# One load queue, a later tanh and a constant-fed warm-up in a fused gated cross-attention block

## The edit

SyncE's queue now issues every load, in a new order: the first layout of the context of pair 0 (`c_sb`) follows x 0 and 1, the second (`ctxT`) follows x 2 and 3, the small tensors follow the context of pair 1, and `w2` goes ahead of the second layout of pair 3. ScalarE begins with its table load, and the tanh of the gates stands behind the first two sigmoids. The tiles `warm` and `ones` are gone, with the two VectorE fills and two waits on TensorE; in their place stand constants that exist at the start of every program, read as broadcasts. There are eleven warm-up products of ones instead of nine of zeros.

```diff
--- before.py
+++ after.py
@@ -41,7 +41,7 @@
 ):
 
 
-    WARM_UPS = 9
+    WARM_UPS = 11
     PR = 3
     NH = 4
 
@@ -60,9 +60,7 @@
         small_sb = sb("small_sb", [P, SMALL])
 
         ident = sb("ident", [P, P])
-        ones = sb("ones", [P, P])
         neg_half = sb("neg_half", [P, 2])
-        warm = sb("warm", [P, 512], BF16)
 
         stats1 = sb("stats1", [P, B, 6])
         mv1 = sb("mv1", [P, B, 2])
@@ -104,6 +102,8 @@
         z_ps = [banks[4], banks[5]]
         o_ps = [banks[6], banks[7]]
         mean_ps = banks[7]
+        ones = nc.const_aps.tensor(1.0, [P, P], F32)
+        warm = nc.const_aps.tensor(1.0, [P, 512], BF16)
 
         b1_of = [small_sb[:, j:j + 1] for j in range(FC)]
         gates = small_sb[:, FC:FC + 2]
@@ -115,8 +115,7 @@
         ct_in = [sem(f"ct_in{i}") for i in range(PAIRS)]
         w_in = [sem("w1_in"), sem("w2_in")]
         small_in = sem("small_in")
-        warm_zero, ident_zero, ident_one, half_ready, ones_ready = (
-            sem("warm_zero"), sem("ident_zero"), sem("ident_one"), sem("half_ready"), sem("ones_ready"))
+        ident_zero, ident_one, half_ready = sem("ident_zero"), sem("ident_one"), sem("half_ready")
         stats1_done, mv1_done, var1_done, rstd1_done, q_done = (
             sem("stats1_done"), sem("mv1_done"), sem("var1_done"), sem("rstd1_done"), sem("q_done"))
         scores_done, probs_done, pv_done, tg_done, x1_done = (
@@ -153,17 +152,20 @@
 
             load_x(0, 0, 1)
             load_x(1, 1, 2)
+            load_c(0)
             load_x(2, 2, 4)
+            load_ct(0)
             load_c(1)
             load_ct(1)
+            sp.dma_start(small_sb[:, :], small).then_inc(small_in, 16)
             sp.dma_start(w1_sb[:, :, :, :], w1).then_inc(w_in[0], 16)
             load_x(3, 4, 6)
             load_c(2)
             load_ct(2)
             load_x(4, 6, 8)
             load_c(3)
+            sp.dma_start(w2_sb[:, :, :], w2).then_inc(w_in[1], 16)
             load_ct(3)
-            sp.dma_start(w2_sb[:, :, :], w2).then_inc(w_in[1], 16)
             for b in range(B):
                 sp.wait_ge(out_done, b + 1)
                 sp.dma_start(out[:, b, :], out_sb[:, b, :]).then_inc(stored, 16)
@@ -236,9 +238,6 @@
 
         @block.scalar
         def _(act_e):
-            act_e.dma_start(c_sb[:, 0:2, :], ctx[:, 0:2, :]).then_inc(c_in[0], 16)
-            act_e.dma_start(ctxT[:, 0:2, :, :], ctx_t[:, 0:2, :, :]).then_inc(ct_in[0], 16)
-            act_e.dma_start(small_sb[:, :], small).then_inc(small_in, 16)
             nc.scalar.preload_act_table(ACT.Sigmoid)
 
             def sigmoid(b):
@@ -277,10 +276,10 @@
                 act_e.wait_ge(act_done, u + 1)
                 nc.scalar.activation(act_hi[:, u, :], h_ps[u % NH][:, :], ACT.Copy).then_inc(hi_scalar, 1)
 
+            sigmoid(0)
+            sigmoid(1)
             act_e.wait_ge(small_in, 16)
             nc.scalar.activation(tg[:, :], gates, ACT.Tanh).then_inc(tg_done, 1)
-            sigmoid(0)
-            sigmoid(1)
             sigmoid(2)
             abs_sum(0, 0)
             sigmoid(3)
@@ -319,9 +318,6 @@
 
         @block.vector
         def _(dve):
-            nc.vector.memset(warm[:, :], 0.0).then_inc(warm_zero, 1)
-            nc.vector.memset(ones[:, :], 1.0).then_inc(ones_ready, 1)
-
             def stats_x(b):
                 dve.wait_ge(x_in[x_of[b]], 16)
                 nc.vector.bn_stats(stats1[:, b, :], x_sb[:, b, :]).then_inc(stats1_done, 1)
@@ -496,7 +492,7 @@
                 pe.wait_ge(abs_done[i], 2)
                 if i == 1:
                     pe.wait_ge(sum_done, 1)
-                mm = nc.tensor.matmul(mean_ps[:, 0:2], ones[:, :], row_abs[:, i, :], start=True, stop=True)
+                mm = nc.tensor.matmul(mean_ps[:, 0:2], ones, row_abs[:, i, :], start=True, stop=True)
                 mm.then_inc(mean_done, 1)
 
             def up(u):
@@ -532,11 +528,9 @@
                                               start=(j == 0 and n == 0), stop=(j == FC - 1 and n == 1))
                 mm.then_inc(o_done, 1)
 
-            pe.wait_ge(warm_zero, 1)
             for _ in range(WARM_UPS):
-                nc.tensor.matmul(o_ps[1][:, :], warm[:, 0:P], warm[:, :], start=True, stop=True)
+                nc.tensor.matmul(o_ps[1][:, :], warm[:, 0:P], warm, start=True, stop=True)
             pe.wait_ge(ident_one, 1)
-            pe.wait_ge(ones_ready, 1)
             scores(0)
             scores(1)
             pv(0)
```

## The program it belongs to

```python
# x, ctx: (8, 128, 256); w1: (1024, 256); w2: (256, 1024); all float32
def xattn(Q, K, V):
    s = sigmoid(einsum('bdn,bdm->bnm', Q, K) / sqrt(128))
    return einsum('bvn,bnm->bvm', V, s)

def ffn(x, w1, b1, w2, b2):      # quant: clip(round(w / mean|w|), -1, 1)
    h = gelu(einsum('bsd,fd->bsf', x, quant(w1)) + b1)   # exact gelu
    return einsum('bsf,df->bsd', h, quant(w2)) + b2

x = x + tanh(g_xattn) * xattn(layernorm(x), ctx, ctx)
x = x + tanh(g_ffn) * ffn(layernorm(x), w1, b1, w2, b2)
```

## The kernel as it stood

| what | before |
|---|---|
| median of 2 runs | 65.52 us (64.56 to 66.48) |
| profiled execution, own time | 65.21 us |
| its span, first to last instruction | 63.4 us |
| mean granted TensorE clock | 0.973 |
| TensorE busy (matmul) | 53.7 us, 85% |
| VectorE busy | 42.7 us, 67% |
| ScalarE busy | 34.0 us, 54% |
| GpSimd busy | 23.6 us, 37% |
| read from HBM | 5.38 MB |
| chain that ended last | PE 40%, DVE 17%, DMA 15%, ACT 8%, POOL 6% |

### Its profile

How to read it: one execution, slowest core, us unless ns; L and a number is a source line. 1 busy time by engine, 2 the same in 40 slices (tenths; PEclk the granted TensorE clock), 3 DMA queues, 4 the chain that set the end, 5 groups by cost and what they waited for, 6 DMA issues and landing times.

```text
span 63.4 us, 1059 instructions
## 1 busy us (share of the span) xinstructions
PE 53.7 (85%) x349; PEld 46.4 (73%) x349; DVE 42.7 (67%) x94; ACT 34.0 (54%) x67; POOL 23.6 (37%) x46
## 2 busy tenths in 40 slices
PE   2991669999997994999896489999999999999920
PEld 0320357887774872999794579999999999999910
DVE  2036355588999999258999999989195692951330
ACT  0610213099297399989999994390935719100000
POOL 4008127006689499886058999200000000000000
PEclk9999955999999999999999999999999999999999
DMA  0799999999500000000000000002200202014112
GB/s 0 201 324 212 350 415 399 403 416 418 234 21 0 0 0 0 5 0 0 0 21 0 0 0 0 0 0 93 82 1 0 83 0 83 0 37 133 36 52 83
DMA packets 3462, 6.50 MB, mean 103 GB/s; under 512 B 384, under 2 KB 1792, under 8 KB 3200
## 3 DMA queue, kind: packets, MB, share of 16 engines
q1 hardware_dynamic: 3024, 5.77, 25.2%
q10 hardware_dynamic: 432, 0.66, 3.6%
HBM read 5.38 MB, written 1.05 MB: 101 GB/s over the span
## 4 chain that ended last, share of the span: by engine, by line
PE 40%; DVE 17%; DMA 15%; ACT 8%; POOL 6%; issue 5%; SPq 4%; POOLq 0%
PE bank L531 25%; DMA x_sb<-in_x 15%; PE bank L516 13%; DVE t L359 6%; ACT bank L273 5%; DVE q_sb L333 2%; DVE stats L327 2%; SPq L146 2%; ACT act_hi L278 2%; POOL neg_mean L194 2%; DVE act_lo L381 2%; ACT w_sign L260 1%; PE bank L481 1%; POOL rstd L186 1%; DVE stats L344 1%
## 5 line engine op out<-in xcount | busy, mean ns | idle before, releaser
L273 ACT ACTIVATE bank<-bank,small_sb 128x256 f32<-128x256 f32 x32 | 12.9, 448 | 7.0 <-PE bank L516 6.9
L516 PE MATMUL bank<-zT_hi,t 128*128 128x256 f32 x64 | 16.0, 288 | 0.2 <-DVE act_lo L381 0.2
L531 PE MATMUL bank<-t,act_hi 128*128 128x256 f32 x64 | 15.6, 284 | 0.3 <-DVE t L359 0.3
L531 PE MATMUL bank<-t,act_lo 128*128 128x256 f32 x64 | 15.6, 283 | 0.0
L516 PE MATMUL bank<-zT_lo,t 128*128 128x256 f32 x64 | 15.5, 280 | 0.0
L381 DVE TENSOR_TENSOR act_lo<-bank,act_hi 128x512 fp32r<-128x512 f32 x16 | 10.8, 684 | 4.2 <-ACT act_hi L278 4.0
L531 PEld LDWEIGHTS bank<-t,act_hi 128*128 128x128 f32 x64 | 12.2, 191 | 0.4 <-issue 0.4
L516 PEld LDWEIGHTS bank<-zT_hi,t 128*128 128x128 f32 x64 | 12.1, 189 | 0.4 <-issue 0.4
L531 PEld LDWEIGHTS bank<-t,act_lo 128*128 128x128 f32 x64 | 12.3, 192 | 0.0
L516 PEld LDWEIGHTS bank<-zT_lo,t 128*128 128x128 f32 x64 | 12.1, 189 | 0.0
L471 PE MATMUL bank<-c_sb,q_sb 128*128 128x256 f32 x32 | 9.1, 420 | 2.5 <-DVE q_sb L333 2.5
(11 more groups left out here) (36 smaller groups left out, 54.1 us busy)
## 6 DMA issues: line engine op xcount, KB each, us to landing
w_sb<-in_w SPq DMA_DIRECT2D x2, 1024.0 KB, 10.2
out_x<-z_sb SPq DMA_DIRECT2D x8, 128.0 KB, 1.9
x_sb<-in_x SPq DMA_DIRECT2D x3, 256.0 KB, 9.2
c_sb<-in_ctx SPq DMA_DIRECT2D x3, 256.0 KB, 9.1
ctxT<-in_ctx_t SPq DMA_DIRECT2D x3, 256.0 KB, 9.2
c_sb<-in_ctx ACTq DMA_DIRECT2D x1, 256.0 KB, 3.5
x_sb<-in_x SPq DMA_DIRECT2D x2, 128.0 KB, 3.5
ctxT<-in_ctx_t ACTq DMA_DIRECT2D x1, 256.0 KB, 4.1
```

What stands on the lines that cost most here:

```text
L273: op = nc.scalar.activation(part, part, ACT.Gelu, bias=b1_of[(u % UNITS) * PER_UNIT + i])
L516: mm = nc.tensor.matmul(h_ps[u % NH][:, i * PAIR_T:(i + 1) * PAIR_T], t1[:, j0 + i, c, :], part[:, c, k * PAIR_T:(k + 1) * PAIR_T], start= ...
L531: mm = nc.tensor.matmul(o_ps[b % 2][:, 0:N], part[:, u, at:at + D], t2[:, j, :], start=(j == 0 and n == 0), stop=(j == FC - 1 and n == 1))
```

## Forecast, written ahead of the run

The prediction took the kernel as bound by its loads up to 13.1 us; of 1 to 2 us won in front nearly all is absorbed, 0.5 us kept: 65.5 - 0.5 = 65.0 us, between 63.6 and 66.3.

## Timing with the edit

The kernel now needs 1.5% more time.

| what | before | after |
|---|---|---|
| median of 10 and 11 runs | 65.07 us (64.44 to 66.48) | 66.11 us (65.07 to 66.73) |
| ratio, 95% interval | | 1.015 (1.008 to 1.022) |
| profiled execution, own time | 65.21 us | 66.05 us |
| its span | 63.4 us | 64.3 us |
| last VectorE result ready | 61.14 us | 61.22 us |

The account below looks back on a forecast made before the run.

Parts of the forecast that it names:

- the sum: Whole kernel: 1 to 2 us won in front, nearly all absorbed, about 0.5 us kept; 65.5 - 0.5 = 65.0 us.
- The rival that was named for slower: Before x 4 and 5: TensorE waits longer, clock halves, threshold about 1.5 us later, 67.0 us; chance of slower 0.17.
- loads that mix less give back 0.5 us: Loads: moving 645 KB from the second queue into the first mixes them less and keeps about 0.5 us.
- The second score products: Front part: they start near 7.3 us; both score products together cost 1.0 us less at full clock.
- The gain in front turns into waiting: Front part: done 1 to 2 us sooner, nearly all absorbed waiting for x 4 and 5, landing within 0.5 us of 13.1.
- The first score products: Front part: they start near 5.7 us, where they started at 6.26 us before.

## Looking back

### Why the prediction was wrong

The forecast was 65.0 us, 0.5 us under the 65.5 us that it started from; measured were 66.11 us against 65.07.

**Main cause.** The last store landed late. In the changed kernel a 16 KB transfer on the instruction queue started at 61.77 us and held one of 16 DMA engines for 0.95 us just as the last store began; that engine's eight 1 KB packets went out behind it, until 63.40 us, where the other fifteen engines were done by 62.58. SyncE's last wait grew from 1.5 to 2.3 us, 0.8 us of the 0.84 by which the two profiled executions differ (65.21 and 66.05 us). A second trace of the changed kernel shows it again (packet at 61.80 us, wait 2.7 us). In six other traces, of before and of five variants, the packet lies elsewhere, and the wait is 1.5 us in each. With TensorE made to wait for the stores before it ends, the packet came behind them, and the median was 65.59 us beside 65.97 for the changed kernel without that wait and 65.38 for before.

How much of the medians it explains is less sure than what it does in a trace. Of twelve executions of the changed kernel eleven have a span of 64.1 to 64.9 us and one of 63.2; of six more, five have 64.0 to 64.9 us and one 63.6. That fits a last store that is hit in most executions, but the hit was seen only in the two with a trace, and a late last result can lengthen a span as well.

That the transfer is TensorE's is read from its timing and not shown: in both traces it starts 1.0 us after TensorE's sequencer has ended (60.75 and 60.80 us), and it came behind the stores where TensorE was made to end behind them. The Trainium skill ("Runtime: NRT & Kernel Launch", section "Instruction fetch mechanics") has each engine's instructions refilled in 16 KiB blocks by a DMA queue of its own, the cost "mostly hidden". The size agrees with the 16384 bytes here; hidden it is at 58.4 us, where it delayed a store no one waits for, and not at 61.8 us. The same skill ("DMA: Bandwidth & Descriptors", section "Queues, rings and completion order") has an engine take turns between queues and drain a whole packet before it switches; the eight store packets that begin as the 0.945 us packet ends agree.

**The step that failed first: the sum stopped at the computing.** It went from the loads through the front part and took the end as given. No term stood for the final wait for the stores, and there the runs showed 0.8 us. The rival that was named for slower (TensorE waits longer for x and falls to half clock, 67.0 us) was another one.

**The second: "loads that mix less give back 0.5 us" was wrong in sign.** In the first 4.3 us two queues moved 215 GB/s at 70% busy engines before, one queue 139 at 56%. It goes with the loads: in six traces with the new loads it was 138 to 148 GB/s, in two with the old ones 204 and 215; whether by the single queue or by the new order, no run separates. The second score products, forecast near 7.3 us, began at 8.58, since x of sequences 2 and 3 reached VectorE at 7.49 us (7.36 before). The last part of x (sequences 6 and 7) landed at 15.94 us and now holds the chain; the last result came 0.08 us later instead of 0.5 earlier. With the loads, the table load and the tanh changed alone, and the old warm-up, the ratio to before was 1.005 (1.0004 to 1.010). From the later median of 65.07 us the 0.5 us would have led to 64.6, 1.5 us under the measured time; the two steps, 0.8 and 0.6 us in the traces, make up nearly all of that.

**"The gain in front turns into waiting" held.** The first score products were forecast near 5.7 us and came at 5.65; the second cost 1.10 us instead of 2.04; x of sequences 4 and 5 landed at 13.1 us as before, and VectorE's wait for it grew from 0.15 to 1.09 us.

**The half clock was named as the way to slower, and is not what made the traced executions slower.** In the two traces of the changed kernel the granted clock was 1.00 from 6.0 us to the last product, and the second score products took 1.10 us. For the other executions it is not shown: their spans were 64.2 us at a mean granted clock of 0.963 as at 1.000, but the mean is no safe sign, since it was 1.000 too where the early products took twice their time. The risk itself is real. With nine warm-up products in place of eleven the score products took twice their time from 5.73 us to about 13 us, the last result came 0.57 us later, and the median of four was 66.62 us; with the new warm-up and the old loads half clock to 15.0 us put the last result 1.5 us later in one execution (67.26 us). With the old warm-up and the new loads half clock until 12.6 us cost nothing that the chain shows: the last result came 0.16 us later, and its chain hangs on x of sequences 6 and 7, which landed at 16.08 us. It is not shown that the pause ahead of the first scores causes half clock: 0.97 us of pause stood ahead of it in the run with nine products, 1.06 us ahead of full clock in the second trace of the changed kernel.

**What stays open.** What decides the place of the instruction transfer. It was taken to follow TensorE's instruction count. With sixteen more instructions it came at 58.65 us, but with TensorE's program of before and only the loads moved it came at 64.81 us and not at 58.42, and with TensorE's new program and the old loads behind the span. Nor does TensorE's end alone set it: with nine warm-up products TensorE ended at 61.32 us and the transfer came at 65.31. The transfer before it moved as well, to 42.3 and 42.8 us in the two traces with the hit and to 44.1 us or later in the other six; and those two are also the only ones without an early half-clock stretch, which no run separates from the hit. How often it hits in executions without a trace, of either kernel, is not known.

### What to carry to other kernels

Close the sum at the last landing, not at the last result: look at which packets share the DMA engines with the final store, and at SyncE's last wait. An instruction transfer cost nothing here over a store that no one waits for, and 0.8 and 1.2 us of wait over the last one. Its place is not fixed by TensorE's program: it moved even where only other engines' instructions were edited. And a front part that is ahead of the load it hangs on wins nothing by starting earlier: x of sequences 4 and 5 landed at 13.1 us in both kernels.

### What was unexpected of the hardware

- A 16 KB instruction transfer took 0.9 to 1.4 us in these traces and went, as the order of the packets shows, through one DMA engine; it delays a store spread over 16 engines by the wait of a single one (landing 2.6 and 3.1 us after its issue instead of 1.9).
- The same bytes, loaded through one queue in a new order, kept the DMA engines less busy at the start than through two: 0.56 against 0.70, and 139 GB/s against 215, in the first 4.3 us.
- The half-clock stretch of the early products lay differently in each trace, from none to one that ended at 15.0 us. It cost nothing where the chain hung on a later load, and the last result came 1.5 us later where the products themselves held the chain.
